# One core: the attention layers' row maxima added by VectorE for half of the heads and given as bias of the exponentials for the other half, and the weights of a tile transposed one period later

## The edit

The maxima are no longer transposed, and no matmul adds them. For the first bank (eight heads) VectorE adds the negated maxima to the scores and writes the result to SBUF, where one exponential works in place. For the second bank ScalarE runs one exponential per head, with the head's negated maximum as bias and the sum of the row accumulated into `rs`; VectorE then sums only the first half. In periods without hidden layer four of these exponentials stand behind the copies of the first two transposes and four behind the second copy of v; in periods with it all eight stand ahead of the first gelu. The weights of tile t - 1 are transposed in period t between the projections, ahead of the results of tile t - 2, and the weighted sums of tile t - 1 move behind the first transposes of tile t + 1. The diff without declarations and constants:

```diff
 
         def is_tile(n):
             return 0 <= n < NT
@@ -1210,14 +1206,12 @@
 
         turns, use = [], {}
         for t in range(FIRST_PERIOD, PERIODS):
-            if is_tile(t):
-                turns.append(("max", t))
+            if is_tile(t - 1):
+                turns += [("pt", t - 1, 0), ("pt", t - 1, 1)]
             if is_tile(t - 2):
                 turns += [("on", t - 2, 0), ("on", t - 2, 1)]
             if job(t, 5) is not None:
                 turns.append(("out", job(t, 5)))
-            if is_tile(t):
-                turns += [("pt", t, 0), ("pt", t, 1)]
             if is_tile(t + 1):
                 turns += [("qk", t + 1, 0), ("qk", t + 1, 1)]
             if job(t, 4) is not None:
...
@@ -1501,22 +1492,6 @@
                                     start=False, stop=(hp == PAIRS - 1), skip_group_check=True)
                     last.then_inc(score_done, 1)
 
-                def turn_max(n):
-                    emptied(pe, ("max", n))
-                    pe.wait_ge(max_done, 2 * n + 2)
-                    nc.tensor.transpose(bank(("max", n))[:, 0:128], nmx[:, :], ident[:, :]).then_inc(turn_done, 1)
-
-                def shift(n):
-
-                    pe.wait_ge(mt_ready, n + 1)
-                    if n == 0:
-                        pe.wait_ge(pick_ready, 1)
-                    for e in range(2):
-                        last = nc.tensor.matmul(PS[e], mt[:, :],
-                                                pick[:, e, :].unsqueeze(2).broadcast_to([32, PAIRS, 2 * WIN]), start=False, stop=True,
-                                                skip_group_check=True)
-                    last.then_inc(shift_done, 1)
-
                 def weights_across(n, e):
                     emptied(pe, ("pt", n, e))
                     if e == 0:
@@ -1605,26 +1580,22 @@
                     if is_tile(t + 2):
                         project(t + 2, 0)
                         project(t + 2, 1)
-                    if is_tile(t):
-                        turn_max(t)
+                    if is_tile(t - 1):
+                        weights_across(t - 1, 0)
+                        weights_across(t - 1, 1)
                     if is_tile(t - 2):
                         turn_result(t - 2, 0)
                         turn_result(t - 2, 1)
-                    if is_tile(t):
-                        shift(t)
                     if is_tile(t + 2):
                         project(t + 2, 2)
                         project(t + 2, 3)
                     if job(t, 5) is not None:
                         mlp_output(job(t, 5))
-                    if is_tile(t - 1):
-                        weigh(t - 1)
-                    if is_tile(t):
-                        weights_across(t, 0)
-                        weights_across(t, 1)
                     if is_tile(t + 1):
                         turn_qk(t + 1, 0)
                         turn_qk(t + 1, 1)
+                    if is_tile(t - 1):
+                        weigh(t - 1)
                     if job(t, 4) is not None:
                         hidden(job(t, 4), 0)
                     if is_tile(t + 1):
...
@@ -1688,16 +1659,25 @@
 
                 def maximum(n):
                     dve.wait_ge(score_done, n + 1)
-                    if n:
-                        dve.wait_ge(turn_done, use[("max", n - 1)] + 1)
                     for e in range(2):
                         nc.vector.tensor_reduce(nmx[:, e * PAIRS:(e + 1) * PAIRS],
                                                 PS[e].rearrange("p (h j) -> p h j", j=2 * WIN),
                                                 AX.X, ALU.max, negate=True).then_inc(max_done, 1)
 
+                def shift(n):
+
+
+                    dve.wait_ge(max_done, 2 * n + 1)
+                    if n:
+                        dve.wait_ge(turn_done, use[("pt", n - 1, 0)] + 1)
+                        dve.wait_ge(rsum_done, n)
+                    nc.vector.tensor_tensor(pw[:, 0, :, :], PS[0].rearrange("p (h j) -> p h j", j=2 * WIN),
+                                            nmx[:, 0:PAIRS].unsqueeze(2).broadcast_to([128, PAIRS, 2 * WIN]),
+                                            ALU.add).then_inc(shift_done, 1)
+
                 def sum_weights(n):
                     dve.wait_ge(exp_done, n + 1)
-                    nc.vector.tensor_reduce(rs[:, :, :], pw[:, :, :, :], AX.X, ALU.add).then_inc(rsum_done, 1)
+                    nc.vector.tensor_reduce(rs[:, 0, :], pw[:, 0, :, :], AX.X, ALU.add).then_inc(rsum_done, 1)
                     dve.wait_ge(rsum_done, n + 1)
                     nc.vector.reciprocal(rr[:, :, :], rs[:, :, :]).then_inc(rr_ready, 1)
 
...
@@ -1765,12 +1744,17 @@
                     if is_tile(t - 2):
                         low_result(t - 2, 0)
                         low_result(t - 2, 1)
+                    if is_tile(t - 1):
+                        sum_weights(t - 1)
+                    if is_tile(t):
+                        shift(t)
                     if is_tile(t + 2):
-                        sum_squares(t + 2, 0)
                         rotate(t + 2, 2)
                         rotate(t + 2, 3)
                     if job(t, 5) is not None:
                         final(job(t, 5))
+                    if is_tile(t + 2):
+                        sum_squares(t + 2, 0)
                     if is_tile(t - 1):
                         normalize(t - 1, 0)
                         normalize(t - 1, 1)
@@ -1780,8 +1764,6 @@
                         sum_squares(t + 2, 1)
                     if job(t, 4) is not None:
                         gated(job(t, 4), 1)
-                    if is_tile(t):
-                        sum_weights(t)
                     if job(t, 4) is not None:
                         gated(job(t, 4), 2)
                     if job(t, 2) is not None:
...
@@ -1805,19 +1787,21 @@
                         act.wait_ge(v2_loaded, v2_count[n])
                     nc.scalar.activation(tv[:, n % 2, i * CH:(i + 1) * CH], PK[i], ACT.Copy).then_inc(v_read, 1)
 
-                def copy_max(n):
-                    act.wait_ge(turn_done, use[("max", n)] + 1)
-                    if n:
-                        act.wait_ge(shift_done, n)
-                    nc.scalar.activation(mt[:, :], bank(("max", n))[0:32, 0:TILE], ACT.Copy).then_inc(mt_ready, 1)
-
-                def exponentials(n):
+                def exponentials_shifted(n):
                     act.wait_ge(shift_done, n + 1)
+                    nc.scalar.activation(pw[:, 0, :, :], pw[:, 0, :, :], ACT.Exp)
+
+                def exponentials(n, heads):
                     if n:
                         act.wait_ge(turn_done, use[("pt", n - 1, 1)] + 1)
-                        act.wait_ge(rsum_done, n)
-                    nc.scalar.activation(pw[:, :, :, :].rearrange("p e h j -> p (e h j)"), ps[:, 0:2 * CH],
-                                         ACT.Exp).then_inc(exp_done, 1)
+                        act.wait_ge(rr_ready, n)
+                    act.wait_ge(max_done, 2 * n + 2)
+                    for h in heads:
+                        last = nc.scalar.activation(pw[:, 1, h, :], PS[1][:, h * 2 * WIN:(h + 1) * 2 * WIN], ACT.Exp,
+                                                    bias=nmx[:, PAIRS + h:PAIRS + h + 1],
+                                                    accum_out=rs[:, 1, h:h + 1])
+                    if h == PAIRS - 1:
+                        last.then_inc(exp_done, 1)
 
                 def copy_weights(n, e):
                     act.wait_ge(turn_done, use[("pt", n, e)] + 1)
...
@@ -1913,24 +1895,24 @@
                     if is_tile(t + 2):
                         square(t + 2, 0)
                         square(t + 2, 1)
-                    if is_tile(t):
-                        copy_max(t)
+                    if is_tile(t - 1):
+                        copy_weights(t - 1, 0)
+                        copy_weights(t - 1, 1)
                     if is_tile(t - 2):
                         copy_result(t - 2, 0)
                         copy_result(t - 2, 1)
-                    if is_tile(t):
-                        exponentials(t)
                     if is_tile(t + 2):
                         square(t + 2, 2)
                         square(t + 2, 3)
                     if is_tile(t):
-                        copy_weights(t, 0)
-                        copy_weights(t, 1)
+                        exponentials_shifted(t)
                     if job(t, 4) is not None:
                         affine(job(t, 4))
                     if is_tile(t + 1):
                         copy_qk(t + 1, 0)
                         copy_qk(t + 1, 1)
+                    if is_tile(t):
+                        exponentials(t, range(PAIRS if job(t, 4) is not None else PAIRS // 2))
                     if job(t, 4) is not None:
                         gelu(job(t, 4), 0)
                     if is_tile(t + 1):
@@ -1941,6 +1923,8 @@
                         gelu(job(t, 4), 1)
```

(18 more changed lines are left out.)

## What the kernel has to compute

```python
for i in range(DEPTH):
    x = attn_layer(shift_tokens(x), Wqkv[i], q_scale[i], k_scale[i], Wo[i]) + x
    x = ffn_layer(shift_tokens(x), ln_g[i], ln_b[i], W1[i], b1[i], W2[i], b2[i]) + x
...
sim = jnp.einsum('bhwie,bhwje->bhwij', bq, bk2) * QK_SCALE
sim = jnp.where(mask, -jnp.finfo(sim.dtype).max, sim)
attn = jax.nn.softmax(sim, -1)
out = jnp.einsum('bhwij,bhwje->bhwie', attn, bv2)
```

## Baseline

| | before |
|---|---|
| time, median of 3 | 4461.04 us (4445.39 to 4462.44) |
| profiled execution | 4453.36 us, span 4451.3 us |
| PE, DVE, ACT, POOL busy in 2000 to 2400 us | 379.13, 301.32, 254.17, 252.11 us |
| maxima of one bank, DVE line 1694, 128x8 from 128x512 | 686 ns |
| sum of all weights of a tile, DVE line 1700, 128x16 from 128x1024 | 1207 ns |
| rotation, DVE line 1674, 128x512 with PSUM | 683 ns |

### Its profile

One profiled execution on the slowest core, in us unless ns is written; L12 is line 12 of the kernel. 1 busy time (PEld: TensorE's weight loads), 2 busy tenths in 40 slices (PEclk: granted clock), 3 DMA queues, 4 the chain that ended last, 5 costly groups with the idle time before them and its releaser, 6 DMA issues. The chain is left out here.

```text
span 4451.3 us, 161745 instructions
## 1 busy us (share of the span) xinstructions
PE 3982.7 (89%) x69962; PEld 2703.1 (61%) x70154; DVE 3161.9 (71%) x4790; ACT 2691.3 (60%) x4870; POOL 2434.7 (55%) x2168
## 2 busy tenths in 40 slices
PE   7789999999999999999999999999999994588887
PEld 5567666666766676666667666766666662122223
DVE  5577777777777777777777777777777765477755
ACT  5456666666666666666666666666666653266655
POOL 3476566666666666666666666666665651211105
PEclk9899999999999999999999999999999997599978
DMA  1123222232223322223222232322222220211100
GB/s 45 35 72 82 65 64 65 70 90 67 68 61 77 79 74 65 64 70 84 70 67 69 66 87 62 76 60 73 68 66 65 66 70 29 36 30 25 27 9 24
DMA packets 163974, 271.58 MB, mean 61 GB/s; under 512 B 40260, under 2 KB 49476, under 8 KB 162244
## 3 DMA queue, kind: packets, MB, share of 16 engines
q1 hardware_dynamic: 163272, 261.26, 23.8%
HBM read 23.84 MB, written 4.19 MB: 6 GB/s over the span
## 5 line engine op out<-in xcount | busy, mean ns | idle before, releaser
L1390 POOL TENSOR_TENSOR tr_qm<-tr_qm,tr_qn 128x1024 f32<-128x1024 f32 x384 | 910.6, 2378 | 377.8 <-DVE tr_qn L1677 375.8
L1800 ACT ACTIVATE tr_sqr<-ps 128x512 f32<-128x512 f32 x768 | 458.1, 597 | 603.2 <-PE ps L1455 570.5
L1384 POOL TENSOR_TENSOR tr_qm<-tr_qm,tr_rn 128x1024 f32<-128x1024 f32 x384 | 723.4, 1906 | 15.1
L1455 PE MATMUL ps<-tr_whi,tr_xhi 128*128 128x512 f32 x1152 | 559.9, 486 | 27.6 <-POOL tr_xlo L1399 14.6
L1674 DVE TENSOR_TENSOR tr_qm<-ps,tr_rope 128x512 f32<-128x512 f32 x768 | 524.3, 683 | 40.0 <-ACT tr_sqr L1800 33.7
L1677 DVE TENSOR_TENSOR tr_qn<-ps,tr_rope 128x512 f32<-128x512 f32 x768 | 522.0, 680 | 0.0
L1558 PE MATMUL ps<-ident,tr_qm 128*128 128x128 f32 x3072 | 432.5, 281 | 56.1 <-ACT tr_pt L1826 47.9
L1694 DVE TENSOR_REDUCE tr_nmx<-ps 128x8 f32<-128x512 f32 x384 | 247.4, 686 | 325.7 <-PE ps L1497 325.7
L1826 ACT ACTIVATE tr_pt<-ps 128x512 f32<-128x512 f32 x384 | 209.4, 595 | 428.8 <-PE ps L1525 428.8
L1685 DVE TENSOR_REDUCE tr_ss<-tr_sqr 128x16 f32<-128x1024 f32 x384 | 463.6, 1207 | 0.0
L1455 PE MATMUL ps<-tr_wlo,tr_xhi 128*128 128x512 f32 x1152 | 459.6, 399 | 0.3 <-issue 0.3
(11 more groups left out here) (242 smaller groups left out, 8162.2 us busy)
## 6 DMA issues: line engine op xcount, KB each, us to landing
tr_v<-tr_tv SPq DMA_DIRECT2D x1152, 128.0 KB
tr_v<-tr_tv SPq DMA_DIRECT2D x672, 64.0 KB
tr_wraw<-in_tr_wqkv SPq DMA_DIRECT2D x6, 1536.0 KB
tr_xs<-xa SPq DMA_DIRECT2D x48, 128.0 KB, 2.5
tr_xf<-xa SPq DMA_DIRECT2D x48, 128.0 KB, 2.3
tr_xs<-xa SPq DMA_DIRECT2D x48, 127.8 KB, 3.0
tr_xf<-xa SPq DMA_DIRECT2D x48, 127.8 KB, 2.3
sm_qs<-sm_hi SPq DMA_DIRECT2D x64, 64.0 KB
```

Of the source, the lines that this page charges most:

```text
L1384: nc.gpsimd.tensor_tensor(x, x, rn[:, n % 2, i, :].unsqueeze(2).broadcast_to([128, HEADS, DH]), ALU.mult).then_inc(scaled, 1)
L1390: nc.gpsimd.tensor_tensor(x, x, qn[:, 2 * i:2 * i + 2, :], ALU.add).then_inc(add_done, 1)
L1455: last = nc.tensor.matmul(out, x[:, par, tokens], wt[:, col:col + CH], start=(k == 0), stop=(k == 2))
L1800: nc.scalar.activation(sqr[:, i, :], PK[i % 2], ACT.Square).then_inc(sq_done, 1)
```

## Expected

It took TensorE, busy 379 of 400 us in fixed order with ScalarE and VectorE, as the bound. Four periods losing some 2.5 us, over 48 groups, made about 110 us; it predicted 4550 us, range 4350 to 4690.

## Timing with the edit

The edit cost 2.5% of the run time.

The kernel became slower: 4571.82 us, median of four runs (4558.98 to 4574.78), against 4459.36 us for the kernel before in the same comparison. The ratio is 1.0253, 95% interval 1.0223 to 1.0282. The profiled execution has a span of 4572.8 us.

The account below looks back on a forecast made before the run.

Parts of the forecast that it names:

- The small exponentials take 2 us per tile: ScalarE, second bank: eight one-head exponentials put at 2 us from smallest instructions of 230 to 250 ns; over 1.3 us more per tile.
- the way to the other side: Small exponentials under 200 ns hide behind weighted sums; TensorE's 0.75 us per tile comes through: 4330 us; faster, chance 0.30.
- The first gelu comes 1.5 to 2 us later: Hidden-layer period: eight exponentials between copies of k and first gelu delay TensorE's next transposes by 1.5 to 2 us.
- The period with the MLP's output gains 0.7 us: Period with the MLP's output: expected to become about 0.7 us shorter.
- The period with the mean loses 1.4 us, the one with the variance 0.3 us: Mean: four exponentials ahead of the next scores cost about 1.4 us; variance: about 0.3 us lost.
- the sum, reciprocal and addition on VectorE would let little of TensorE's gain through in two of four periods: VectorE work ahead of the second pair of rotations, replacing a 1.2 us sum of squares, holds back most of TensorE's gain.
- The wait for the rotations that it foresaw: The projection of v waits for the second pair of rotations, behind VectorE's sum, reciprocal and addition; no separate size given.
- Four periods lose some 2.5 us, 48 such groups about 110 us: Total over the four kinds of period: some 2.5 us lost per group, about 110 us over 48 groups.
- 150 to 200 us could come off TensorE: TensorE: dropping the maxima's transpose and two matmuls, about 0.75 us plus waiting per tile, could return 150 to 200 us.

## Afterwards

### Why the prediction was right, and where its steps were not

The prediction said slower, 4550 us; measured were 4571.82 us, beside 4459.36 us for the kernel before. The main cause is the one it named: in the periods with a hidden layer eight exponentials of one head each stand on ScalarE between the copies of k and the first gelu, and TensorE's next transposes wait for that gelu. With these eight replaced by two wide ones in these 48 of 192 periods alone (without subtraction of the maxima and row sums), and all else as in the kernel after, the kernel took 4452.78 us beside 4454.54 us for the kernel before: the whole loss. The wide ones took 0.67 us ahead of the gelu's table load, the eight 2.49 us, and these periods fell from 22.17 to 19.61 us.

*The small exponentials take 2 us per tile.* Nearly right: they start 0.29 us apart, 2.3 us for eight, which also rules out the way to the other side that the prediction named (well under 200 ns each, hidden, 4330 us). The prediction took the price from the smallest activations and did not count a second instruction for each row sum. With the row sums alone left out of the kernel after, the small exponentials start 0.2 us apart, and the kernel took 4477.46 us. The Trainium skill's page "ScalarE: Activation LUTs" gives, in "What ACT_TABLE_LOAD costs", about 280 ns and 0.833 ns per column for an activation with its bias in memory, an estimate of 333 ns for 64 columns; the trace of the kernel without row sums agrees with 328 ns.

*The first gelu comes 1.5 to 2 us later.* It comes 1.3 us later into its period (12.62 us against 11.29 in one such period of each), since the copies of k now begin 1.0 us sooner (7.88 us into the period against 8.90). The period still grew by 2.04 us, because of something the prediction left out: behind the wait of about 2 us the granted clock of TensorE fell to 0.5, the lower of its two levels, for some 3 us in 14 of 24 such periods. These lasted 22.97 us, the other ten 21.73 us, so the clock is worth about 0.7 us on average, an estimate.

*The period with the MLP's output gains 0.7 us.* Wrong: it lost 0.83 us. The step that failed is the order in which the two shared PSUM banks come free. Before, the weighted sums and the first transposes of the weights stood between the MLP's output matmul and the next work that needs its bank. The change moved both away, and the second transposes of k now need that bank soon after the matmul: TensorE got there early and waited 1.6 us until VectorE, with both rotations done, had read the output. VectorE's read also begins later, 9.06 us into the period on average against 8.64 before. With the read put between the two rotations, and nothing else changed in the kernel after, the kernel took 4499.92 us, and this period fell from 19.56 to 18.40 us, 0.33 us below before. So the late read is the cause; no run put the weighted sums back, and how much the moved work and how much the later read made of the wait stays open.

*The period with the mean loses 1.4 us, the one with the variance 0.3 us.* Wrong in the sum, right in the mechanism for the first: the scores do wait 1.2 us for the last small exponential. But ahead of that wait the period gains: in the middle one of these periods the projection of v begins 8.0 us after the first maxima instead of 8.7 us. The step that failed is that the sum, reciprocal and addition on VectorE would let little of TensorE's gain through in two of four periods. The wait for the rotations that it foresaw is there, but takes only about 0.5 us, in some four of five of these periods. The period with the mean lost 0.27 us and the one with the variance gained 0.50 us.

*Four periods lose some 2.5 us, 48 such groups about 110 us.* Measured 2.64 us and 127 us by the period averages. The terms of the prediction add up to 2.5 to 3.0 us, and 48 times 2.5 is 120 and not 110. Its own sum on 4461 us so gives about 4580 us; the 4550 us that it states is lower, and it does not say why. That the sum is so near is partly luck: the mean's and variance's periods were put 1.9 us too dear, and the output's period 1.5 us too cheap, and these stand against each other.

*150 to 200 us could come off TensorE.* Not shown, and more than any run gave. With two wide exponentials in every period and the early read together the kernel took 4339.13 us beside 4451.01 us, 2.3% faster; but it leaves out the subtraction of the maxima and the row sums for half of the heads, so these 112 us are no gain of a complete kernel. The early read alone, a complete kernel, stays 1.1% slower than before. In points of the ratio to the kernel before, from 0.9768 for that kernel to 1.0253 for the kernel after are 4.85, about 216 us. About 112 us of them went when the small exponentials ahead of the gelu alone were made wide, about 65 us with the early read alone. The remaining 39 us are put down to the small exponentials of the other periods, which no run took out alone. This is an estimate, as the parts overlap: the early read also took 0.36 us off the periods with a hidden layer, and by the averages the periods with the mean and the variance together became 1.16 us shorter, 56 us in 48 groups.

The Trainium skill's page "Perfetto Trace Analysis" says in "Optimizing Scalar/DVE Operations" that each ScalarE operation has an overhead of its own and that grouping into larger operations can improve throughput if the engine is saturated. The first half agrees: for the same 512 columns, eight exponentials of 64 took 1.6 us without row sums, two of 256 took 0.66 us. The condition was not met here: in the kernel after ScalarE was busy for 696 us between 1000 and 2000 us. Its small operations cost time all the same, because its fixed order put them ahead of what TensorE waited for.

### What to carry to other kernels

Price work that is moved to an engine with time to spare by what stands behind it in that engine's order, not by its busy share: in this kernel eight small operations ahead of one gelu, 1.8 us more than two wide ones that did less, cost as much as the whole loss of 2.5%. When work in an order is moved out of a gap, look who used that gap: a shared buffer that came free in it may now be waited for, as the bank of the MLP's output was. Use a per-row sum or bias that forces one instruction per head only where ScalarE has nothing behind it that TensorE needs.

### What the hardware showed beyond that

A row sum of an activation appears as an instruction of its own on ScalarE, 237 ns in the trace and 0.09 us more from start to start. TensorE's granted clock was 1.00 in all but nine of 191 periods of the kernel before. In the kernel after it fell to 0.5, the lower level, behind waits of 2.1 us inside a period that was otherwise busy, in 14 of 21 cases among the 24 periods; the other three of the 24 waited 0.9 to 1.4 us and kept 1.00. What parts the 14 from the seven no run shows. With the wait for the gelu at 0.3 us none of 24 fell where the wide exponentials stood in these periods alone, and one of 24 where they stood in every period.
